# A recurrent kernel's four streams: the order of their cells is changed from alternating to pairwise

## The chip, the cores and the metric

The kernel runs on one core of one Trainium2 chip. The metric is the device time of one execution in microseconds (us), the median of several runs. The core has five engines that each follow their own list of instructions in order: TensorE (PE, with its weight loads shown apart as PEld), VectorE (DVE), ScalarE (ACT), GpSimd (POOL) and SyncE (SP), which here only issues DMAs. They wait for one another through semaphores.

## What is computed

The input x is 128 batches of 128 nodes with 128 features; adj is a 128 x 128 matrix. All is fp32.

```
h = relu(layernorm(x));  x = x + U @ (relu((U.T @ h) @ W1 + b1) @ W2 + b2)     # U: eigenvectors of a Laplacian of adj
h = relu(layernorm(x))
h = relu(adj @ (h @ Wg0 + bg0));  h = relu(adj @ (h @ Wg1 + bg1))
for p in 1..4:                         # one LSTM per window length p, 128 // p windows per batch
    run p LSTM steps over each window of p nodes; write the last hidden state to the window's last node
x = x + h
```

An LSTM step computes four gates i, f, g, o as sigmoid or tanh of x_t @ Wih.T + h @ Whh.T + bias, then c = f * c + i * g and h = o * tanh(c). The first step of a window has no previous h and c: it needs neither Whh nor the gate f.

## The kernel before

The kernel first finds the eigenvectors, then runs the first graph layer, then, from 524 us on, the second layer with the LSTMs. Only this last stage is touched. It is a loop of 8 iterations (ROUNDS), each over 16 batches: four streams i = 0..3 of four batches each. Each stream has its own two PSUM banks and its own SBUF buffers.

A stream does, in one iteration, the items LIN, ZED and CONV (the graph layer), then eleven cells c0 to c10, then TURN (turn back and add to x), and MIX of the next iteration. c0 and c1 are the two halves of p = 1; c2, c3 are the two steps of p = 2; c4 to c6 of p = 3; c7 to c10 of p = 4. The columns per gate are 256 for c0 to c3, 168 for c4 to c6, 128 for c7 to c10. In this text a *light* cell is the first step of a window (c0, c1, c2, c4, c7: three gates, three products), a *heavy* cell a later step (c3, c5, c6, c8, c9, c10: four gates, eight products, x first and then h). (2,c3) is cell c3 of stream 2.

One list, ORDER, says in which order the items are worked; TensorE, ScalarE and VectorE all loop over it (lines 958, 677 and 1696). It begins with LIN of the four streams, and streams 2 and 3 run one slot behind streams 0 and 1:

```
ORDER = [(LIN, i) for i in range(STREAMS)] + [(n, i) for slot in range(ZED, TURN + 1)
       for i, n in ((0, slot), (2, slot - 1), (1, slot), (3, slot - 1)) if n > LIN] + ...
```

What each engine does with a cell that stands at place k of the list:

- TensorE (lines 925 to 954). A light cell first waits until the hidden state of the same stream's previous cell is written (the first cell waits for CONV's result instead). A heavy cell first waits for the previous cell's tanh, issues the two x products of gates i and f (line 939), then waits for the previous hidden state (line 942) and issues the rest (lines 944, 949, 952). The semaphore for ScalarE is raised once, after the last product.
- ScalarE (lines 677 to 692). It waits for the cell's products, does the gates i, g and (heavy) f, then *the tanh of the item before it in the list* (`if waiting: cell_tanh`), then the gate o. The tanh of the cell at place k therefore stands behind the first gates of the cell at place k+1. If place k+1 holds no cell but CONV or TURN, the tanh comes at once. At c5, c6, c8 and c9 one normalization of the next iteration (line 635) follows.
- VectorE (lines 1696 to 1721). It does the cell state (light: one product, line 1651; heavy: lines 1654, 1655, 1657), and then the hidden state of the item before it in the list (line 1666, or 1668 for the last step of a window). The hidden state of place k therefore stands behind the cell state of place k+1.

A stream's next cell stands four places later, k+4, in the old order and in the new one. At the end of the list come MIX of the four streams (not in the last iteration) and TURN of streams 2 and 3. In iteration 0 VectorE also takes layer norm statistics (line 1619, four instructions per item) behind c3, c5 and c6 of each stream.

Of the kernel before, what the change touches and what calls it, by code (L numbers as in the profile page):

```python
# [28 lines left out]
STREAMS = 4  # L29
# [30 lines left out]
def build(nc, t_in, out):  # L60
    with ExitStack() as ctx:
# [79 lines left out]
        def per_stream(name):  # L141
# [12 lines left out]
        PARTS = sum(2 for _, j, _, _ in CELLS if j)  # L154
        MIX, LIN, ZED, CONV, CELL = range(5)
        TURN = CELL + len(CELLS)
        ORDER = [(LIN, i) for i in range(STREAMS)] + [(n, i) for slot in range(ZED, TURN + 1)
               for i, n in ((0, slot), (2, slot - 1), (1, slot), (3, slot - 1)) if n > LIN] + [(TURN + 1, i) for i in range(STREAMS)] + [(TURN, i) for i in (2, 3)]
        NORM_AT = [c for c, (p, j, _, _) in enumerate(CELLS) if p > 2 and j][:GB]
        adj_in = sem("adj_in")  # L160
        consts = sem("consts")
# [78 lines left out]
        pair = leaf3[LP, 17 * LEAF:19 * LEAF].rearrange("p (b r c) -> p b r c", r=2, c=2)  # L240
# [255 lines left out]
        def _(act):  # L496
# [175 lines left out]
            def second_layer(it, more):  # L672
# [3 lines left out]
                waiting = None  # L676
                for n, i in ORDER:
                    c = n - CELL
# [27 lines left out]
        def _(pe):  # L706
# [249 lines left out]
            def second_layer(it, more):  # L956

                for n, i in ORDER:
                    if n == LIN:
# [19 lines left out]
        def _(dve):  # L979
# [713 lines left out]
            def second_layer(it, more, extra=None):  # L1693

                waiting = None
                for n, i in ORDER:
                    if n == LIN:
# [54 lines left out]
```

## Time and profile before

| | before |
|---|---|
| median of 3 runs (lowest, highest) | 1262.68 us (1262.18, 1263.22) |
| the profiled execution: its time, its span | 1262.68 us, 1261.0 us |
| TensorE matmul busy, of the span | 1190.5 us, 94% |
| VectorE busy | 927.4 us, 74% |
| ScalarE busy | 905.1 us, 72% |
| GpSimd busy | 336.2 us, 27% |

The span is the time from the first to the last recorded instruction. Busy time adds up the recorded instructions of an engine; matmuls are pipelined, so one matmul's record overlaps the next, and the distance from start to start is its cost in a row of matmuls. One fp32 product shows as two matmul records.

### The profile page before, as it was taken

How to read it: one execution, taken by the hardware profiler on the slowest of the kernel's cores; microseconds unless marked ns; L12 is line 12 of the kernel's file. 1: busy time of each engine (PE TensorE's matmuls, PEld its weight loads, DVE VectorE, ACT ScalarE, POOL GpSimd, SP SyncE). 2: the span in 40 equal slices, each digit the busy share in tenths (PEclk: the TensorE clock that was granted, in tenths of full speed). 3: DMA queues.
4: the chain of work that ended last, by engine and by line, in shares of the span. 5: the costliest groups of instructions: out<-in, count | busy, mean ns of one | idle time of the engine just before them, and what ended most of it. 6: DMA issues, size and time to landing. Idle time of an engine off the chain costs nothing.

```text
span 1261.0 us, 26031 instructions
## 1 busy us (share of the span) xinstructions
PE 1190.5 (94%) x7973; PEld 1071.0 (85%) x7973; DVE 927.4 (74%) x4498; ACT 905.1 (72%) x3309; POOL 336.2 (27%) x1175
## 2 busy tenths in 40 slices
PE   9999999997663799999999999999999999999998
PEld 7888888876653688889889999999899899899898
DVE  8999999999999677757755755755745645656655
ACT  6788888877992022489579589589579579588676
POOL 0488888888888500000300000000000000000000
PEclk9999999998896899999999999999999999999999
DMA  9600000000000033000100100100100100000001
GB/s 263 157 2 2 2 2 3 2 1 1 1 1 1 1 101 100 1 1 2 34 0 0 34 0 0 34 0 0 33 0 0 33 0 8 25 0 17 17 1 34
DMA packets 43628, 28.83 MB, mean 23 GB/s; under 512 B 1520, under 2 KB 39440, under 8 KB 43536
## 3 DMA queue, kind: packets, MB, share of 16 engines
q1 hardware_dynamic: 43536, 27.81, 8.1%
q8 instruction: 33, 0.54, 0.2%
q14 instruction: 59, 0.48, 0.1%
HBM read 19.42 MB, written 8.39 MB: 22 GB/s over the span
## 4 chain that ended last, share of the span: by engine, by line
PE 50%; POOL 26%; issue 18%; DVE 3%; POOLq 1%; DMA 1%; ACT 0%; SPq 0%; DVEq 0%
PE bank L949 15%; PE bank L939 11%; PE bank L944 8%; PE bank L952 7%; POOL leaf L477 3%; PE bank L921 2%; POOL leaf L453 2%; PE bank L913 2%; POOL leaf L459 2%; PE bank L892 2%; PE bank L907 2%; POOL leaf L474 1%; POOL leaf L414 1%; POOL leaf L421 1%; PE bank L900 1%
## 5 line engine op out<-in xcount | busy, mean ns | idle before, releaser
L662 ACT ACTIVATE BIG<-bank,bias 128x128 f32<-128x128 f32 (+2 forms) x544 | 230.4, 423 | 125.7 <-PE bank L952 70.3
L949 PE MATMUL bank<-spare,wT 128*128 128x256 f32 (+2 forms) x1408 | 311.2, 321 | 0.0
L662 ACT ACTIVATE PV<-bank,bias 128x128 f32<-128x128 f32 (+2 forms) x704 | 303.9, 435 | 0.0
L949 PEld LDWEIGHTS bank<-spare,wT 128*128 128x128 f32 x1408 | 234.7, 191 | 13.2
L939 PE MATMUL bank<-spare,wT 128*128 128x128 f32 (+2 forms) x1088 | 222.2, 315 | 0.0
L1654 DVE TENSOR_TENSOR BIG<-BIG,PV 128x128 f32<-128x128 f32 (+2 forms) x192 | 62.9, 328 | 198.6 <-ACT BIG L662 198.6
L939 PEld LDWEIGHTS bank<-spare,wT 128*128 128x128 f32 x1088 | 170.2, 191 | 7.4
L952 PE MATMUL bank<-spare,wT 128*128 128x128 f32 (+2 forms) x768 | 169.7, 303 | 0.0
L670 ACT ACTIVATE spare<-spare 128x128 f32<-128x128 f32 (+2 forms) x352 | 134.3, 381 | 13.7 <-DVE spare L1657 10.4
L944 PE MATMUL bank<-spare,wT 128*128 128x128 f32 (+2 forms) x768 | 139.2, 304 | 0.0
L952 PEld LDWEIGHTS bank<-spare,wT 128*128 128x128 f32 x768 | 125.2, 191 | 3.3
L944 PEld LDWEIGHTS bank<-spare,wT 128*128 128x128 f32 x768 | 113.8, 191 | 5.1 <-DVE spare L1666 2.2
L1651 DVE TENSOR_TENSOR spare<-BIG,PV 128x256 f32<-128x256 f32 (+2 forms) x160 | 60.5, 378 | 71.2 <-ACT PV L662 71.2
L736 PE MATMUL bank<-base 128*128 128x256 f32 x252 | 85.4, 421 | 0.0
L643 ACT ACTIVATE PV<-bank,b 128x512 f32<-128x512 f32 x32 | 22.0, 687 | 85.5 <-PE bank L869 85.5
L1657 DVE TENSOR_TENSOR spare<-BIG 128x128 f32<-128x128 f32 (+2 forms) x192 | 62.9, 328 | 6.6
L738 PEld LDWEIGHTS bank<-A,base 128*128 128x128 f32 x254 | 37.7, 187 | 35.4 <-DVE A L1100 35.0
L635 ACT ACTIVATE ahead<-X,ln 128x128 f32 (+1 forms) x128 | 64.7, 517 | 0.0
L1655 DVE TENSOR_TENSOR BIG<-BIG,spare 128x128 f32<-128x128 f32 (+2 forms) x192 | 61.6, 321 | 0.0
L1666 DVE TENSOR_TENSOR spare<-PV,spare 128x128 f32<-128x128 f32 (+2 forms) x192 | 61.6, 321 | 0.0
L809 PE MATMUL bank<-base,ahead 128*128 128x128 f32 x128 | 24.1, 319 | 38.1 <-ACT ahead L604 21.7
L1668 DVE TENSOR_TENSOR spare<-PV,spare 128x256 f32<-128x256 f32 (+2 forms) x160 | 59.8, 374 | 0.4 <-ACT spare L670 0.4
(495 smaller groups left out, 2780.2 us busy)
## 6 DMA issues: line engine op xcount, KB each, us to landing
spare<-in_x SPq DMA_DIRECT2D x32, 256.0 KB, 3.9
out<-X SPq DMA_DIRECT2D x32, 256.0 KB, 2.3
spare<-in_L_gnn_Wih SPq DMA_DIRECT2D x4, 256.0 KB, 5.0
spare<-in_L_gnn_Whh SPq DMA_DIRECT2D x4, 256.0 KB, 4.1
W<-in_L_gnn_W SPq DMA_DIRECT2D x2, 64.0 KB, 3.1
Wg<-in_L_gnn_Wg SPq DMA_DIRECT2D x2, 64.0 KB, 2.7
adj<-in_adj SPq DMA_DIRECT2D x1, 64.0 KB, 1.8
X<-in_x SPq DMA_DIRECT2D x4, 0.5 KB, 17.8
```

Source lines behind the costliest of these rows:

```text
L635: ins = nc.scalar.activation(hs[i][:, b * D:(b + 1) * D], X[:, at, :].rearrange("p b d -> p (b d)"), ACT.Relu, bias=ln[:, 3, at], scale=ln ...
L662: last = nc.scalar.activation(gate_out[q][i][:, 0:T], gate(i, q, T), ACT.Tanh if q == GATE_G else ACT.Sigmoid, bias=bias[:, at:at + 1])
L670: nc.scalar.activation(tS[i][:, 0:T], cS[i][:, 0:T], ACT.Tanh).then_inc(tanh_ready[i], 1)
L736: nc.tensor.matmul(banks[0][:, 0:2 * N], x_wide, base[:, 0:2 * N], start=True, stop=True).then_inc(xb_ready, 1)
L939: last = nc.tensor.matmul(gate(i, q, T), wT[:, 0, p - 1, q * D:(q + 1) * D], xt, start=True, stop=(j == 0))
L944: last = nc.tensor.matmul(gate(i, q, T), wT[:, 1, p - 1, q * D:(q + 1) * D], hS[i][:, 0:T], start=False, stop=True)
L949: last = nc.tensor.matmul(gate(i, q, T), wT[:, 0, p - 1, q * D:(q + 1) * D], xt, start=True, stop=(j == 0))
L952: last = nc.tensor.matmul(gate(i, q, T), wT[:, 1, p - 1, q * D:(q + 1) * D], hS[i][:, 0:T], start=False, stop=True)
L1654: V.tensor_tensor(gI[i][:, 0:T], gI[i][:, 0:T], gG[i][:, 0:T], ALU.mult).then_inc(cell_part[i], 1)
L1655: V.tensor_tensor(gF[i][:, 0:T], gF[i][:, 0:T], cS[i][:, 0:T], ALU.mult).then_inc(cell_part[i], 1)
L1657: V.tensor_tensor(cS[i][:, 0:T], gI[i][:, 0:T], gF[i][:, 0:T], ALU.add).then_inc(cell_ready[i], 1)
L1666: V.tensor_tensor(hS[i][:, 0:T], gO[i][:, 0:T], tS[i][:, 0:T], ALU.mult).then_inc(hidden_ready[i], 1)
```

## The change

One line changes: within a slot, the two streams at the same cell now stand next to each other. The first and last parts of ORDER stay.

```diff
-        ORDER = [(LIN, i) for i in range(STREAMS)] + [(n, i) for slot in range(ZED, TURN + 1)
-               for i, n in ((0, slot), (2, slot - 1), (1, slot), (3, slot - 1)) if n > LIN] + [(TURN + 1, i) for i in range(STREAMS)] + [(TURN, i) for i in (2, 3)]
+        ORDER = [(LIN, i) for i in range(STREAMS)]             + [(n, i) for slot in range(ZED, TURN + 1) for pair, n in (((0, 1), slot), ((2, 3), slot - 1))
+               for i in pair if n > LIN] + [(TURN + 1, i) for i in range(STREAMS)] + [(TURN, i) for i in (2, 3)]
```

The slot of c3, as an example, was (0,c3), (2,c2), (1,c3), (3,c2) and is now (0,c3), (1,c3), (2,c2), (3,c2).

## Rows read from the trace of the kernel before

**Rows 1.** One stretch A:B: length, busy us (records) of PE, PEld, DVE, ACT, POOL, clock.

```profile
617.00:709.00 92.00, 91.95 (x628) 85.88 (x627) 55.40 (x160) 70.15 (x221) 0.00 (x0) 1.00 0.04 12
```

**Rows 2.** Chain that ended last, from 600 us: start, length, what.

```profile
796.13 3.57 PE bank L892 x32
...
887.66 3.57 PE bank L892 x32
```

**Rows 3.** Timelines of PE, then PEld, then ACT, slots of c2 and c3: start, length, work.

```profile
649.32 0.59 PE L939 MATMUL bank<-spare,wT 128*128 128x256 f32 x2
...
650.61 0.45 PE L939 MATMUL bank<-spare,wT 128*128 128x168 f32 x2
...
651.47 1.03 PE L939 MATMUL bank<-spare,wT 128*128 128x256 f32 x4
652.37 1.13 PE L944 MATMUL bank<-spare,wT 128*128 128x256 f32 x4
653.34 0.59 PE L949 MATMUL bank<-spare,wT 128*128 128x256 f32 x2
...
652.37 0.73 PEld L944 LDWEIGHTS bank<-spare,wT 128*128 128x128 f32 x4 [0.28 <-DVE spare L1666]
...
649.52 0.48 ACT L662 ACTIVATE BIG<-bank,bias 128x256 f32<-128x256 f32 x1 [1.48 <-PE bank L952]
```

**Rows 4.** Timeline of DVE there: hidden state of (2,c2).

```profile
651.89 0.42 DVE L1666 TENSOR_TENSOR spare<-PV,spare 128x256 f32<-128x256 f32 x1
```

**Rows 5.** Timelines of PE, then DVE, at the 168-column cells.

```profile
670.20 0.73 PE L939 MATMUL bank<-spare,wT 128*128 128x168 f32 x4
...
672.28 0.33 DVE L1668 TENSOR_TENSOR spare<-PV,spare 128x168 f32<-128x168 f32 x1
```

**Rows 6.** Timelines of PE, then DVE, at the 128-column cells; L900 is TURN.

```profile
677.71 0.39 PE L939 MATMUL bank<-spare,wT 128*128 128x128 f32 x2
...
678.38 0.74 PE L939 MATMUL bank<-spare,wT 128*128 128x168 f32 x4
...
699.87 0.64 PE L900 MATMUL bank<-base,spare 128*128 128x128 f32 x4
700.34 0.61 PE L939 MATMUL bank<-spare,wT 128*128 128x128 f32 x4
...
701.72 0.28 DVE L1668 TENSOR_TENSOR spare<-PV,spare 128x128 f32<-128x128 f32 x1
```

**Rows 7.** Timeline of PE: the last iteration's end.

```profile
1253.41 0.39 PE L952 MATMUL bank<-spare,wT 128*128 128x128 f32 x2
1254.12 0.74 PE L900 MATMUL bank<-base,spare 128*128 128x128 f32 x4 [0.33 <-DVE spare L1668]
1256.29 0.75 PE L900 MATMUL bank<-base,spare 128*128 128x128 f32 x4 [1.42 <-DVE spare L1668]
```

**Rows 8.** Timelines of PE and ACT: light cells of 256 columns, CONV (L921).

```profile
629.86 1.05 PE L921 MATMUL bank<-adjT,spare 128*128 128x128 f32 x8
630.75 0.60 PE L939 MATMUL bank<-spare,wT 128*128 128x256 f32 x2
...
639.82 0.59 PE L939 MATMUL bank<-spare,wT 128*128 128x256 f32 x2
...
633.55 0.47 ACT L662 ACTIVATE BIG<-bank,bias 128x256 f32<-128x256 f32 x1
...
634.94 0.48 ACT L662 ACTIVATE BIG<-bank,bias 128x256 f32<-128x256 f32 x1
```

**Rows 9.** Timeline of DVE: two hidden states there; statistics of iteration 0.

```profile
634.76 0.42 DVE L1668 TENSOR_TENSOR spare<-PV,spare 128x256 f32<-128x256 f32 x1
...
638.96 0.42 DVE L1668 TENSOR_TENSOR spare<-PV,spare 128x256 f32<-128x256 f32 x1
...
554.12 0.86 DVE L1619 BATCH_NORM_STATS2 stats<-X 128x6 f32<-128x128 f32 x4
```

**Rows 10.** A stretch before the stage, at the lower clock (columns as in Rows 1).

```profile
410.00:415.00 5.00, 5.00 (x25) 4.94 (x25) 4.52 (x21) 0.00 (x0) 4.74 (x11) 0.50 0.00 0
```

## The prediction

> **What bounds the kernel now.** I read the page first (the table above): TensorE is busy for 94% of the span, the other engines for at most 74%. Then the stretches: in the second iteration of the stage TensorE is busy for 91.95 of 92.00 us at a granted clock of 1.00, ScalarE for 70.15, VectorE for 55.40 [rows 1]. Then the chain: MIX begins at 796.13 and at 887.66, so an iteration takes 91.53 us, and the steps of the chain there are TensorE's [rows 2]. In the steady iterations the other engines are always just in time, and a new order can take from TensorE at most the little that it loses now. What matters is how close each handover is, so I read the timelines of the engines side by side at the cells [rows 3 to 9]. The reader is to see the distance from the end of an item on TensorE to the hidden state that its neighbour in the list needs.
>
> **The rule of a handover.** The change adds and removes no instruction. It moves waits. The hidden state of the cell at place k comes behind the first gates (ScalarE) and the cell state (VectorE) of place k+1. So I take as *need* the time from TensorE's end of k+1 to the moment at which TensorE can go on with the stream's cell at k+4, and as *cover* what TensorE has to do meanwhile: the items k+2 and k+3, and, if k+4 is heavy, its x products of i and f.
>
> Need if k+1 is heavy:
> - 256 columns: the item behind (1,c3) starts at 649.32, so (1,c3) ends there; ScalarE starts at 649.52 [rows 3] and the hidden state of the item before it ends at 651.89 + 0.42 = 652.31 [rows 4]: 2.99 us. The waiting weight load starts at 652.37 [rows 3], 0.06 later. The first products after a real wait take longer: four transposes 0.74 to 0.75 us instead of 0.64 [rows 6, 7], so 0.11 more. Need 3.16.
> - 168 columns: 670.20 to 672.28 + 0.33 = 672.61 [rows 5], 2.41 + 0.17 = 2.58.
> - 128 columns: 699.87 to 701.72 + 0.28 = 702.00 [rows 6], 2.13 + 0.17 = 2.30.
>
> Need if k+1 is light, 256 columns: 0.20 to ScalarE's start, then from ScalarE's start at 633.55 [rows 8] to the hidden state's end at 634.76 + 0.42 = 635.18 [rows 9] 1.63, plus 0.17: 2.00.
>
> Costs of the items on TensorE: a light cell has six matmul records, a heavy one sixteen. 256 columns: 650.61 - 649.32 = 1.29 light [rows 3], so 3.44 heavy, 0.86 for the x products of i and f (four records). 168 columns: 651.47 - 650.61 = 0.86 light [rows 3], 2.29 heavy, 0.57. 128 columns: 678.38 - 677.71 = 0.67 light [rows 6], 1.79 heavy, 0.45. CONV 630.75 - 629.86 = 0.89 [rows 8]. TURN 700.34 - 699.87 = 0.47 [rows 6].
>
> The rule can be tested on the old order. (2,c2) is followed by (1,c3), (3,c2), (0,c4), (2,c3): cover 1.29 + 0.86 + 0.86 = 3.01 against 3.16, so 0.15 should be lost. The trace has the x products at 651.47, the h products at 652.37 and the next at 653.34: 0.90 and 0.97 where 0.86 each is free of loss, 0.04 + 0.11 = 0.15 [rows 3]. In the old order a heavy item's neighbours are of the other kind, and this is the only loss among the cells of a steady iteration.
>
> **The new order, place by place.** Both streams of a pair now stand at the same kind of cell. The first stream's hidden state stands behind a heavy item, and what follows are two items of the other pair, which may be short. With k+1 the second of the pair:
>
> - (0,c1), behind (1,c0), CONV, CONV: cover 1.78, need 2.00, loss 0.22. In the old order CONV stood next to each c0, and the tanh came at once.
> - (0,c4), behind (1,c3), (2,c2), (3,c2): 2.58 against 3.16, loss 0.58.
> - (0,c6), behind (1,c5), (2,c4), (3,c4): 0.86 + 0.86 + 0.57 = 2.29 against 2.58, loss 0.29.
> - (2,c6), behind (3,c5), (0,c7), (1,c7): 0.67 + 0.67 + 0.57 = 1.91 against 2.58, loss 0.67.
> - (0,c9), behind (1,c8), (2,c7), (3,c7): 1.34 + 0.45 = 1.79 against 2.30, loss 0.51.
> - (2,c10), behind (3,c9), (0,TURN), (1,TURN): 0.94 + 0.45 = 1.39 against 2.30, loss 0.91.
> - Removed: the 0.15 at (2,c3), which now stands behind two light cells.
>
> All other places where k+1 is heavy have at least one heavy item and more behind it; the tightest are (3,c7) (1.79 + 0.67 = 2.46 against 2.30) and (1,TURN) (1.79 + 0.47 = 2.26 against 2.30, in both orders, so no change). Sum 3.18 - 0.15 = 3.03 us per iteration, 8 x 3.03 = 24.2.
>
> Costed at nothing: the run of eight light cells from (0,c1) to (3,c1). There ScalarE needs 634.94 - 633.55 = 1.39 per cell and TensorE 1.29, so the lead shrinks by 0.10 per cell [rows 8]. At its end now (3,c1) starts at 639.82 [rows 8] and its hidden state is there at 638.96 + 0.42 = 639.38 [rows 9], with 0.17 for the handover 0.27 to spare. The run has the same eight cells in both orders. If that cover were gone, some tenths per iteration would be added. What is queued behind a late hidden state on VectorE is the next cell state, which has slack as TensorE waits too.
>
> Iteration 0 has more: four statistics instructions, 0.86 us [rows 9], stand on VectorE between the hidden states of (0,c3) and (1,c3). The need of (1,c4) grows to about 2.99 + 0.86 + 0.34 + 0.42 + 0.17 = 4.8, with 0.34 and 0.42 for one more VectorE instruction and the hidden state, against 1.29 + 1.29 + 0.58 + 0.86 = 4.0. I take 0.8 once.
>
> The end: (3,c10) is TensorE's last cell, its last two records start at 1253.41 and cost 0.22. The two TURNs lose 1254.12 - 1253.63 = 0.49 and 1256.29 - 1254.12 - 0.48 = 1.69, and about 0.1 in restarts, 2.3 together [rows 7]. In the new order the first of them waits the need of 2.30 and the second finds its data almost there. No change.
>
> Sum 24.2 + 0.8 = 25.0. The profiled execution took 1262.68 us, 1.7 us more than its span, and is the median run: 1262.7 + 25.0 = **1287.7, I say 1287.5 us**, 2.0% slower.
>
> **A rule against it.** The Trainium skill, page "Perfetto Trace Analysis", section "Identifying the Most-Contended Engine", says that matmul busy time is no good measure of TensorE's headroom and that the weight loads' busy share is to be used. By it TensorE would have 92.00 - 85.88 = 6.1 us per iteration free, more than the 3.0 of new waits, and the sum would be near 0. The trace disagrees at one place at least, where 0.15 us of lateness moved the following products by 0.15.
>
> **Rivals.**
> - *The waits are absorbed* by slack that the matmul rows hide, as weight loads idle for 6.1 us per iteration [rows 1]. Against it: the loss at (2,c3) was passed on in full. Time 1262.7.
> - *The needs are shorter.* Where TensorE stands still, ScalarE and VectorE may hand over sooner, and the restart may be hidden. With 0.17 less in each of six waits 8 x 1.0 = 8 us go: 1279.
> - *Faster, through the end of the list.* (0,TURN) and (1,TURN) now come before (2,c10) and (3,c10), so VectorE's additions to X are out of the way when the last hidden states come, and the 2.3 us at the end [rows 7] shrink, with the 8 x 0.15 of (2,c3). At most 3.5 us: 1259.2. It decides only if the six new waits together cost under 0.4 per iteration; against it stand six covers below their needs.
> - *The clock falls.* With many short waits TensorE's granted clock could drop to 1.2 GHz, as in the stretch at 410 us with 0.50 [rows 10]. 5 us at half clock cost 2.5 us of work; once per iteration 20 us: 1307.5. Against it: the clock is 1.00 in the iterations shown. The Trainium skill's page "TensorE: Matmul & The Clock Gate", section "A second HAM failure mode: psum-queue depth-cycling", describes such a fall through frequent short idles between groups of matmuls; no run shows it here yet.
> - *The light run breaks:* its spare 0.27 goes and ScalarE becomes the bound there, 8 x 0.5: 1291.5.
>
> **How the numbers follow.** Forecast 0.80, shorter needs 0.08, light run 0.05, clock 0.03, absorbed 0.03, faster 0.01. The unknown is mostly the restart and the handover, 0.17 in each of six waits (8 us down) and the light run (4 us up). The range 1279 to 1293 holds the forecast, the shorter needs and the light run. About 0.2% is what a measurement of this kernel can tell from no change. Faster 0.01, within 0.2% 0.03, slower 0.96.
>
> **What the changed profile would show.** An iteration of about 94.5 us from MIX to MIX; waits of TensorE for VectorE's hidden states at the six places with about the sizes given, none at (2,c3); iteration 0 longer by one more us; instruction counts and mean times as before; clock 1.00. The forecast is wrong if TensorE's rows at those places stand back to back, if new waits appear within the light run, or if the clock falls.

## The result and the profile after

The changed kernel takes 1286.37 us (median of 4 runs, 1285.43 to 1286.99), the kernel before in the same session 1262.43 us (4 runs, 1261.81 to 1263.22): 23.9 us more. The ratio, taken over more runs than these eight, is 1.0186 with a 95% interval of 1.0175 to 1.0199; 0.001 of a ratio is 1.26 us. The forecast was 1287.5 us, 25.0 us more. All these runs and those below are in the same fast state, except one of the six runs with six cells early, which took 1287.75 us at a mean granted clock of 0.956 for 0.975 and is left out of its ratio.

| | before | after |
|---|---|---|
| the profiled execution: its time, its span | 1262.68, 1261.0 us | 1288.18, 1286.4 us |
| instructions | 26031 | 26031 |
| one steady iteration, from MIX to MIX | 91.53 us | 94.46 us |
| iteration 0, from its first LIN to the next iteration's | 93.03 us | 95.83 us |
| the last iteration, from its first LIN to the end | 94.33 us | 97.48 us |
| from the first LIN to the end | 736.9 us | 760.4 us |

The first line of the page after:

```profile
PE 1206.5 (94%) x7973; PEld 1074.1 (83%) x7973; DVE 929.1 (72%) x4498; ACT 903.5 (70%) x3309; POOL 338.0 (26%) x1175
```

One stretch of 94 us, with the columns of [rows 1]:

```profile
717.00:811.00 94.00, 93.06 (x624) 85.95 (x623) 53.97 (x156) 70.10 (x221) 0.00 (x0) 1.00 0.04 11
```

The instruction counts of the program are the same, and so are ScalarE's busy time (70.10 for 70.15 us) and the clock of 1.00; the iteration is longer. TensorE is idle for 0.94 us of the 94.00, where it was idle for 0.05 of 92.00, although 2.93 us are lost. Busy time hides the rest: the record before a wait runs on into it (by 0.17 us before (0,c4): 749.16 + 1.03 = 750.19, and the products are due at 750.02), and the record behind it lasts longer (0.55 for 0.45). The chain that ended last, in the place of [rows 2]:

```profile
806.74 3.57 PE bank L892 x32
...
901.20 3.57 PE bank L892 x32
```

901.20 - 806.74 = 94.46 us. Where the 2.93 us of an iteration are lost is seen in TensorE's timeline. The rows are from the iteration before this one, as the iterations repeat; they answer to [rows 3], [rows 5] and [rows 6]. A row gives start, length, engine, line and what it does; a note in brackets is idle time before it and who ended it.

```profile
728.18 1.95 PE L921 MATMUL bank<-adjT,spare 128*128 128x128 f32 x16
730.07 0.70 PE L939 MATMUL bank<-spare,wT 128*128 128x256 f32 x2
730.60 0.59 PE L949 MATMUL bank<-spare,wT 128*128 128x256 f32 x2
...
748.73 0.59 PE L939 MATMUL bank<-spare,wT 128*128 128x256 f32 x2
...
750.49 0.55 PE L939 MATMUL bank<-spare,wT 128*128 128x168 f32 x2 [0.30 <-DVE spare L1668]
750.88 0.73 PE L949 MATMUL bank<-spare,wT 128*128 128x168 f32 x4
...
765.48 0.73 PE L939 MATMUL bank<-spare,wT 128*128 128x168 f32 x4
766.23 0.84 PE L944 MATMUL bank<-spare,wT 128*128 128x168 f32 x4
766.90 0.45 PE L949 MATMUL bank<-spare,wT 128*128 128x168 f32 x2
...
775.55 0.39 PE L939 MATMUL bank<-spare,wT 128*128 128x128 f32 x2
...
776.35 0.84 PE L939 MATMUL bank<-spare,wT 128*128 128x168 f32 x4
777.34 0.84 PE L944 MATMUL bank<-spare,wT 128*128 128x168 f32 x4 [0.16 <-DVE spare L1666]
778.02 0.45 PE L949 MATMUL bank<-spare,wT 128*128 128x168 f32 x2
...
786.35 0.71 PE L939 MATMUL bank<-spare,wT 128*128 128x128 f32 x4
787.20 0.71 PE L944 MATMUL bank<-spare,wT 128*128 128x128 f32 x4
787.75 0.39 PE L949 MATMUL bank<-spare,wT 128*128 128x128 f32 x2
...
801.15 1.16 PE L900 MATMUL bank<-base,spare 128*128 128x128 f32 x8
802.49 0.71 PE L939 MATMUL bank<-spare,wT 128*128 128x128 f32 x4 [0.18 <-ACT spare L670]
803.34 0.71 PE L944 MATMUL bank<-spare,wT 128*128 128x128 f32 x4
803.89 0.39 PE L949 MATMUL bank<-spare,wT 128*128 128x128 f32 x2
```

The reader is to take the distance from start to start and subtract the cost without a wait. An idle note in brackets stands at only three of the six places and shows a part of the loss. So, at the second place, (3,c2) starts at 748.73 and (0,c4) at 750.49, 1.76 for 1.29: 0.47; its first two records then take 0.39 for 0.28: 0.11 for the restart.

| waiting cell | foretold | read |
|---|---|---|
| (0,c1) | 0.22 | (730.07 - 728.18 - 1.78) + (0.53 - 0.43) = 0.21 |
| (0,c4) | 0.58 | 0.47 + 0.11 = 0.58 |
| (0,c6) | 0.29 | (0.75 - 0.57) + (0.67 - 0.57) = 0.28 |
| (2,c6) | 0.67 | (0.80 - 0.67) + (0.99 - 0.57) + (0.68 - 0.57) = 0.66 |
| (0,c9) | 0.51 | (0.85 - 0.45) + (0.55 - 0.45) = 0.50 |
| (2,c10) | 0.91 | (1.34 - 0.94) + (0.85 - 0.45) + (0.55 - 0.45) = 0.90 |
| sum | 3.18 | 3.13 |

With the 0.15 removed at (2,c3), 2.98 by the reading, 2.93 by the iteration. The other 0.05 was there before: (1,TURN) took 0.04 longer than (0,TURN) in the old order too (702.64 - 702.13 = 0.51 for the 0.47 of [rows 6]), and the reading counts it into (2,c10), whose two TURNs it put at 0.94. (2,c6) and (2,c10) wait twice, first for the tanh of their previous cell and then for its hidden state.

### The profile page after: what moved, and what is told of

Its sections match the earlier page's. It is cut to its first block, busy times and chain, and to the rows that moved or that the text cites. A ratio compares the mean times of both kernels' runs of the same rounds, so it can differ in the third digit from the quotient of the medians.

```text
span 1286.4 us, 26031 instructions
## 1 busy us (share of the span) xinstructions
PE 1206.5 (94%) x7973; PEld 1074.1 (83%) x7973; DVE 929.1 (72%) x4498; ACT 903.5 (70%) x3309; POOL 338.0 (26%) x1175
## 4 chain that ended last, share of the span: by engine, by line
PE 60%; POOL 26%; DVE 6%; issue 5%; ACT 2%; ACTq 0%; DVEq 0%; POOLq 0%
PE bank L949 15%; PE bank L939 11%; PE bank L944 9%; PE bank L952 8%; POOL leaf L477 3%; PE bank L869 2%; PE bank L921 2%; PE bank L913 2%; PE bank L877 2%; PE bank L907 2%; PE bank L884 2%; PE bank L892 2%; POOL leaf L453 2%; POOL leaf L459 2%; ACT BIG L662 1%
## 5 line engine op out<-in xcount | busy, mean ns | idle before, releaser
L662 ACT ACTIVATE BIG<-bank,bias 128x128 f32<-128x128 f32 (+2 forms) x544 | 227.3, 418 | 160.8 <-PE bank L952 101.5
L662 ACT ACTIVATE PV<-bank,bias 128x256 f32<-128x256 f32 (+2 forms) x704 | 302.6, 432 | 0.0
L939 PE MATMUL bank<-spare,wT 128*128 128x128 f32 (+2 forms) x1088 | 226.4, 319 | 4.1 <-DVE spare L1668 2.7
L952 PE MATMUL bank<-spare,wT 128*128 128x128 f32 (+2 forms) x768 | 169.7, 303 | 0.0
L944 PE MATMUL bank<-spare,wT 128*128 128x128 f32 (+2 forms) x768 | 141.7, 307 | 3.7 <-DVE spare L1666 1.2
L670 ACT ACTIVATE spare<-spare 128x256 f32<-128x256 f32 (+2 forms) x352 | 133.3, 379 | 4.2 <-DVE spare L1657 3.9
```

The lines of the kernel that those rows point to most:

```text
L662: last = nc.scalar.activation(gate_out[q][i][:, 0:T], gate(i, q, T), ACT.Tanh if q == GATE_G else ACT.Sigmoid, bias=bias[:, at:at + 1])
L670: nc.scalar.activation(tS[i][:, 0:T], cS[i][:, 0:T], ACT.Tanh).then_inc(tanh_ready[i], 1)
L939: last = nc.tensor.matmul(gate(i, q, T), wT[:, 0, p - 1, q * D:(q + 1) * D], xt, start=True, stop=(j == 0))
L944: last = nc.tensor.matmul(gate(i, q, T), wT[:, 1, p - 1, q * D:(q + 1) * D], hS[i][:, 0:T], start=False, stop=True)
L952: last = nc.tensor.matmul(gate(i, q, T), wT[:, 1, p - 1, q * D:(q + 1) * D], hS[i][:, 0:T], start=False, stop=True)
```

## The experiments

Theory (handover): TensorE waits because the tanh and hidden state of one stream of a pair stand behind its partner's cell. Rival 1 (bursts): two equal cells in a row overload ScalarE or VectorE. Rival 2: the new order costs TensorE itself time, by banks or operands. The ratios below are to the kernel before on the same chip, in brackets the 95% interval; iterations are read from MIX to MIX in each run's chain, and "the stage" is the time from the first LIN to the end. The interval of a ratio is 1 to 2 us to either side, so the iteration is the finer measure. Line numbers differ by a few from run to run.

**First four runs: hidden states out of the queue.** The edit, on the pairwise order, with a list that differs from run to run. Its entries are (cell, stream), so (3, 0) is (0,c3) of this text:

```diff
+        EARLY = [(0, 0), (3, 0), (5, 0), (5, 2), (8, 0), (9, 2)]
...
                 for n, i in ORDER:                 # ScalarE
                     c = n - CELL
+                    if waiting in EARLY:
+                        cell_tanh(it, *waiting)
+                        waiting = None
                     if n == LIN:
...
                 for n, i in ORDER:                 # VectorE
+                    if waiting in EARLY:
+                        hidden(it, *waiting)
+                        waiting = None
                     if n == LIN:
```

Six cells early. Expected:

> The pairwise order, but the tanh (ScalarE) and the hidden state (VectorE) of the six cells (0,c0), (0,c3), (0,c5), (2,c5), (0,c8), (2,c9) are done before the partner's item instead of behind its first gates and cell state. Theory (handover): the 3.18 us per iteration of the six waits go; the partner streams, which stand next in line, may now wait some tenths, up to 0.5 together. 8 x 2.7 to 8 x 3.2 less than 1286.4: 1261 to 1265, TensorE's iteration 91.5 to 92.1 us. Rival 1 (two equal cells in a row overload ScalarE and VectorE in bursts): the work is the same, and two engines now also wait for each other at six places, so 1286 or more. Rival 2 (the new order costs TensorE itself time, by banks or operands): no change, 1286.

Measured: ratio 1.0032 (1.0018 to 1.0045), 4.0 us over the kernel before; iteration 891.67 - 799.74 = 91.93 us.

Some 20 of 24 us are gone with nothing changed but the place of six tanh and six hidden states in their engines' queues. Both rivals fall. The iteration is within what was expected; the time, 1262.4 + 4.0 = 1266.4 us on the scale of the expectation, is 1.4 us above its range. Iteration 0 and the last take 0.9 more each than before (93.91 and 95.18 us for 93.03 and 94.33), and the partner streams inherit waits: (1,c1) 0.17, (1,c4) 0.28, (2,c3) 0.08. The one at (1,c4), in TensorE's timeline:

```profile
837.47 0.45 PE L943 MATMUL bank<-spare,wT 128*128 128x168 f32 x2
...
838.50 0.55 PE L943 MATMUL bank<-spare,wT 128*128 128x168 f32 x2
838.89 0.73 PE L953 MATMUL bank<-spare,wT 128*128 128x168 f32 x4
```

and in VectorE's, (2,c2)'s cell state and then (1,c3)'s hidden state:

```profile
837.45 0.42 DVE L1655 TENSOR_TENSOR spare<-BIG,PV 128x256 f32<-128x256 f32 x1
838.02 0.43 DVE L1672 TENSOR_TENSOR spare<-PV,spare 128x256 f32<-128x256 f32 x1
```

(0,c4) starts at 837.47 and (1,c4) 1.03 us later instead of 0.86: 0.17 and 0.11 for the restart. It waits for (1,c3)'s hidden state, ready at 838.45.

One cell early, (2,c9). Expected:

> The same at one place, (2,c9) alone. Theory: the wait of (2,c10), 0.91 us by the prediction's rule, goes in each of 8 iterations, nothing takes its place as (3,c10) has more behind it: 7.3 less than 1286.4, 1279. Both rivals: no change, 1286.

Measured: ratio 1.0145 (1.0128 to 1.0162), iteration 93.60 to 93.61 us, 0.85 less than the pairwise order's, where 0.91 was expected; the 0.05 of (1,TURN) stays. The stage is 760.4 - 754.5 = 5.9 us shorter, and by the ratios the time is 0.0041 or 5.2 us less, for 7.3 expected. Nothing comes back at the neighbours in a steady iteration; the rest is missing because iteration 0 gains only 0.17 (95.66 us) and the last 0.61. Why iteration 0 gains so little is told further down.

One cell early, (0,c3). Expected:

> The same at one place, (0,c3) alone. Theory: (0,c4) loses its wait of 0.58 us, but then TensorE comes to (1,c4) sooner, whose hidden state comes at its old time: behind (2,c2)'s, with cover 1.29 + 0.86. Its need, from the end of (2,c2), is set by the end of (1,c3)'s cell state 2.65 us after (1,c3) ended, two more VectorE instructions of 0.34 and 0.42 and 0.17 for the handover, 3.6, against 1.29 + 1.29 + 0.86 = 3.4 of cover from the end of (1,c3). So 0.2 to 0.3 comes back: 8 x 0.3 = 2.4 less, 1284. If the waits are independent of each other, 8 x 0.58 = 4.6 less, 1281.8. Both rivals: no change.

Measured: ratio 1.0182 (1.0165 to 1.0199), not to be told from the pairwise order by time. The iteration is 94.25 us, 0.21 less, and the stage 1.6 us shorter, for 2.4 expected. A wait of 0.58 was worth 0.21: 0.27 came back at (1,c4), and 0.08 at (2,c3):

```profile
842.35 0.45 PE L943 MATMUL bank<-spare,wT 128*128 128x168 f32 x2
...
843.37 0.55 PE L943 MATMUL bank<-spare,wT 128*128 128x168 f32 x2
843.76 0.73 PE L953 MATMUL bank<-spare,wT 128*128 128x168 f32 x4
844.33 1.11 PE L943 MATMUL bank<-spare,wT 128*128 128x256 f32 x4
845.27 1.03 PE L948 MATMUL bank<-spare,wT 128*128 128x256 f32 x4
```

(0,c4) to (1,c4) takes 1.02 for 0.86, and the restart 0.39 for 0.28; the x products of (2,c3) take 0.94 for 0.86. The waits are not independent of each other where both streams of a pair are close to late.

Twelve cells early. Expected:

> The pairwise order with twelve cells early: the six of the first run and (1,c0), (2,c2), (2,c3), (0,c6), (1,c6), (2,c6). Theory: what the partner streams inherited in the first run shrinks as well; a little less time than there, 1262 to 1264. If ScalarE blocks its queue by waiting early for VectorE, the time goes up instead, towards 1270. Both rivals: 1286 or more.

Measured: ratio 1.0021 (1.0012 to 1.0031), 2.7 us over the kernel before, iteration 91.68 us. On the scale of the expectation that is 1265.1 us, 1.1 above its range; the direction is as foretold, and ScalarE's early waiting does no harm.

**Two runs: the same added load in both orders.** The edit puts small activations before chosen tanh; nothing reads what they write. DOSE was 2 for each of the six cells early in the first run. Each added activation waits for the one before it to be complete; a pair puts the tanh back by 0.36 us (for (0,c3), from the third gate's start to the tanh 841.30 to 842.01, where it was 748.37 to 748.72 without the load).

```diff
                     if waiting:
+                        for _ in range(DOSE.get(waiting, 0)):
+                            spent += 1
+                            act.wait_ge(tables, it * PER + spent)
+                            nc.scalar.activation(act_scratch[:], ln[:, 2, 0:1], ACT.Sigmoid).then_inc(tables, 1)
                         cell_tanh(it, *waiting)
```

In the pairwise order. Expected:

> The pairwise order with two small ScalarE instructions more (one column each, 0.20 us, 0.40 together) before the deferred tanh of each of the six cells: 48 places, 19 us of ScalarE work in all. Theory: where the tanh itself ends the need (128 columns and the light cell, where VectorE has little before the hidden state) nearly all of 0.4 comes through, at 256 columns, where VectorE's cell state of the partner ends last, nothing: (0,c1) 0.4, (0,c9), (2,c10), (0,c6), (2,c6) 0.1 to 0.2 each, (0,c4) 0: 0.6 per iteration, 8 x 0.6 = 5 more than the pairwise kernel, 23.9 + 5 = 29 over the kernel before. Rival (ScalarE's load in bursts sets the pace): all of 0.4 at all places, 19 more. Rival (TensorE alone): 0 more.

Measured: ratio 1.0212 (1.0195 to 1.0229), 0.0026 or 3.3 us over the pairwise order; iteration 94.88 us, 0.42 more, for 0.6 expected. Of 19 us added work 3.4 came through by the trace. Three of the six places, (0,c1), (0,c4) and (2,c10):

```profile
820.82 1.95 PE L928 MATMUL bank<-adjT,spare 128*128 128x128 f32 x16
823.00 0.70 PE L946 MATMUL bank<-spare,wT 128*128 128x256 f32 x2 [0.24 <-DVE spare L1675]
...
842.10 1.03 PE L956 MATMUL bank<-spare,wT 128*128 128x256 f32 x4
843.42 0.55 PE L946 MATMUL bank<-spare,wT 128*128 128x168 f32 x2 [0.29 <-DVE spare L1675]
...
894.20 1.15 PE L907 MATMUL bank<-base,spare 128*128 128x128 f32 x8
895.86 0.71 PE L946 MATMUL bank<-spare,wT 128*128 128x128 f32 x4 [0.51 <-ACT spare L672]
896.41 0.70 PE L951 MATMUL bank<-spare,wT 128*128 128x128 f32 x4
896.94 0.39 PE L956 MATMUL bank<-spare,wT 128*128 128x128 f32 x2
```

(0,c1): 2.18 for 1.78, 0.40 instead of 0.11, so 0.3 came through. (0,c4): 1.32 for 0.86, 0.46 lost before the restart as without the load (0.47). (2,c10): it now waits 0.72 instead of 0.40 for the tanh, but no longer for the hidden state, and loses 0.90 in all, as without the load. (0,c6), (2,c6) and (0,c9) also lose what they lost before, within 0.01, where 0.1 to 0.2 each had been expected; the last 0.12 is lost at the neighbours (1,c4), 0.07, and (2,c3), 0.05. So behind a partner's heavy cell VectorE's part ends last and the tanh has slack. At 128 columns too: from the first of VectorE's steps for (3,c9) to the hidden state of (2,c9) it is 896.05 - 895.32 = 0.73 us with the load and 803.00 - 802.27 = 0.73 without. Behind a light cell the tanh is the late one.

In the old order. Expected:

> The same added instructions before the same six tanh in the old order. Theory: there the six places have spare cover, (0,c9) the least; 0 to 0.1 per iteration, at most 1 us over the kernel before. Rival (load in bursts): the added work counts in both orders alike, so as much as in the pairwise order.

Measured: ratio 0.9999 (0.999 to 1.0009), iteration 91.55 us, 0.02 more. The same 19 us of ScalarE work cost next to nothing there: ScalarE's load is not what the pairwise order pays for.

**One run: the cover costed at nothing.** DOSE was 3 for (0,c1) alone, in the run of light cells [rows 8, 9]. Expected:

> The pairwise order with three such instructions (0.6 us) before the tanh of (0,c1) alone, in the run of eight light cells that the prediction costed at nothing with 0.27 to spare at its end. Theory: ScalarE is the slower engine in that run, so the delay stays until its end, and 0.6 - 0.27 = 0.33 come through per iteration: 8 x 0.33 = 2.6 over the pairwise kernel, 26.5 over the kernel before. If the spare is larger than worked out: 0. If there is no spare: 4.8.

Measured: ratio 1.0205 (1.0188 to 1.0222), 2.4 us over the pairwise order; iteration 94.73 us, 0.27 more, 8 x 0.27 = 2.2. The loss is at the last three cells of the run, (1,c2), (2,c1) and (3,c1), as 0.07, 0.10 and 0.10. The three activations put the tanh back by 0.57 us (828.05 for 827.48), so the spare was 0.57 - 0.27 = 0.30, for 0.27 worked out.

**Three runs: a version faster than both.** The old order, with (2,c2), (3,c6) and (1,c10) early. Expected:

> The old alternating order with the tanh and the hidden state of (2,c2), (3,c6) and (1,c10) done early. Theory: the only loss among the cells of the old order, 0.15 us per iteration at (2,c3), goes: 8 x 0.15 = 1.2, and one wait of the first iteration with it: 1 to 1.6 us faster than the kernel before, 0.1%. If the handover is not what (2,c3) waits for: no change.

Measured: ratio 0.9988 (0.9979 to 0.9997), iteration 91.35 us, 0.18 less: the 0.15 of (2,c3) and the 0.04 of (1,TURN). (2,c3) goes on without a loss, 0.86 from the x to the h products:

```profile
833.86 1.03 PE L943 MATMUL bank<-spare,wT 128*128 128x256 f32 x4
834.72 1.03 PE L948 MATMUL bank<-spare,wT 128*128 128x256 f32 x4
```

Streams 2 and 3 exchanged, with three cells early. The list is (2, 3), (6, 2), (10, 1), that is (3,c2), (2,c6) and (1,c10); the expectation calls the first of them (2,c3):

```diff
-               for i, n in ((0, slot), (2, slot - 1), (1, slot), (3, slot - 1)) if n > LIN] + ... + [(TURN, i) for i in (2, 3)]
+               for i, n in ((0, slot), (3, slot - 1), (1, slot), (2, slot - 1)) if n > LIN] + ... + [(TURN, i) for i in (3, 2)]
```

Expected:

> The alternating order with streams 2 and 3 exchanged within a slot, (0, slot), (3, slot - 1), (1, slot), (2, slot - 1), and the tanh and hidden state of (2,c3), (2,c6) and (1,c10) early. Theory: alternation keeps the covers of the old order; stream 2 now begins behind (1,c0) instead of before it, so ZED and CONV of the second pair follow later and their waits for VectorE (some 0.2 per iteration) shrink too: 1.5 to 2.5 us faster than the kernel before. If the order among alternating streams does not matter: as the run with three early cells.

Measured: ratio 0.9985 (0.9976 to 0.9994), not to be told from the run before. The total is in the expected range, but by other gains than those named: the steady iteration is 91.35 us in both. Iteration 0 is shorter (91.36 for 92.86 us), where the last TURN now waits for nothing, and the last is longer (95.08 for 94.15), where the stores queue in another order than the sums become ready.

The last edit lets SyncE's loop over the stores run in the order 0, 1, 3, 2. Expected:

> The exchanged alternating order of the run before, with SyncE's list of stores in the same order, stream 3 before stream 2. In that run's last iteration SyncE issued stream 2's store at 1253.53 and stream 3's at 1254.16, though stream 3's sum had been there since 1252.40. Theory: stream 3's store then leaves early and stream 2's is the last alone, 0.6 us less: 2.5 us faster than the kernel before, ratio 0.998. If the end is set by the last store's landing alone whatever is queued before it: as the run before, 0.9985.

Measured: ratio 0.9973 (0.9964 to 0.9982), 1259.89 us for 1263.16. The last iteration is 94.27 us, 0.81 less than in the run before. It is faster than both kernels; its interval still meets that of the run before.

## Why the prediction was right, and the step that missed

The mechanism and the sizes of its six waits in a steady iteration stand; iteration 0 does not. Point by point:

- *TensorE has nothing to give back in the old order.* Yes; with the old order's own losses removed an iteration is 0.18 us shorter, 0.1%.
- *Need and cover, six waits, 3.18 per iteration.* The places read 3.13, each within 0.01. That the cause is the place in the queues of ScalarE and VectorE was shown by moving just these instructions.
- *0.15 removed at (2,c3).* (2,c3) has no wait among the rows of the changed kernel.
- *The eight light cells at nothing.* Yes, they had 0.30 to spare.
- *What ends the need.* The need was taken from rows as a whole, so it held without saying which engine ends it. The added load showed that behind a heavy cell it is VectorE's part; the expectation had it that at 168 and 128 columns the tanh counts too, which it does not.
- *Iteration 0: the six waits and 0.8 once.* This step missed, twice. Iteration 0 grew by 95.83 - 93.03 = 2.80, not by 3.03 + 0.8 = 3.8. First, the wait at (1,c4) is there, but 0.58 for the 0.8 foretold:

```profile
559.87 0.55 PE L939 MATMUL bank<-spare,wT 128*128 128x168 f32 x2 [0.30 <-DVE spare L1668]
560.25 0.73 PE L949 MATMUL bank<-spare,wT 128*128 128x168 f32 x4
...
561.31 0.55 PE L939 MATMUL bank<-spare,wT 128*128 128x168 f32 x2 [0.32 <-DVE spare L1668]
561.70 0.73 PE L949 MATMUL bank<-spare,wT 128*128 128x168 f32 x4
```

(0,c4) to (1,c4) takes 1.44, of which 0.86 and (0,c4)'s restart of 0.10 are accounted for: 0.48, plus 0.10 for its own restart. Second, the wait at (2,c10), 0.90 in iteration 0 too, hardly counts there, as it falls into a wait that the kernel before had already and that the prediction did not list. In iteration 0 VectorE's list holds, behind the cell state of (3,c10), six more instructions that finish the layer norm statistics (lines 1180 to 1185). They wait for one long instruction of GpSimd (line 492), and the hidden state of (3,c10), which the last TURN needs, stands behind them. GpSimd, VectorE and TensorE in the kernel before:

```profile
603.16 10.58 POOL L492 TENSOR_TENSOR ln<-ln,half 128x64 f32<-128x64 f32 x1 [173.79 <-DVE ln L1175]
613.84 0.55 DVE L1180 RECIPROCAL ln<-ln 128x64 f32<-128x64 f32 x1 [0.81 <-POOL ln L492]
616.51 0.75 PE L900 MATMUL bank<-base,spare 128*128 128x128 f32 x4 [1.20 <-DVE spare L1668]
```

and in the changed kernel:

```profile
607.75 10.58 POOL L492 TENSOR_TENSOR ln<-ln,half 128x64 f32<-128x64 f32 x1 [176.60 <-DVE ln L1175]
618.60 0.55 DVE L1180 RECIPROCAL ln<-ln 128x64 f32<-128x64 f32 x1
621.26 0.74 PE L900 MATMUL bank<-base,spare 128*128 128x128 f32 x4 [0.51 <-DVE spare L1668]
```

From GpSimd's start to the last TURN it is 13.35 us before and 13.51 after, 0.16 more, although (2,c10) waits 0.90 in between: while TensorE waited there, GpSimd's instruction ran on, and VectorE no longer waited for it. So 0.74 of the 0.90 was absorbed, and 2.98 + 0.58 - 0.74 = 2.82, for 2.80 measured. The run with (2,c9) alone early is the test: without the wait at (2,c10), VectorE waits for GpSimd again and the last TURN for VectorE, and iteration 0 is only 0.17 shorter.

```profile
618.94 0.55 DVE L1184 RECIPROCAL ln<-ln 128x64 f32<-128x64 f32 x1 [0.61 <-POOL ln L493]
621.61 0.74 PE L904 MATMUL bank<-base,spare 128*128 128x128 f32 x4 [1.21 <-DVE spare L1672]
```

- *The end, no change.* Nearly. The last iteration takes 97.48 us for 94.33, 3.15 more, where 3.03 were expected: 2.93 until the end of (3,c10) and 0.22 from there (7.55 us for 7.33). The two waits of [rows 7] have become one:

```profile
1281.09 1.23 PE L900 MATMUL bank<-base,spare 128*128 128x128 f32 x8 [2.03 <-DVE spare L1668]
```

The last two records of (3,c10) start at 1278.67 and cost 0.22, so the TURN comes 1281.09 - 1278.89 = 2.20 later; with 0.1 for the restart that is the need of 2.30, as foretold.

- *The sum.* From the first LIN to the end the stage grew by 760.4 - 736.9 = 23.5 us; 25.0 were forecast. 1.0 of the difference is iteration 0; in each of the six steady iterations the loss is 0.10 less than forecast, half of it the 0.05 of (1,TURN) counted twice, and the last takes 0.12 more. The spans of the profiled executions differ by 25.4, as the untouched part before the stage took 2.0 more there (first LIN at 526.02 for 524.07); over all traces of this study the first LIN lies between 522.7 and 526.5, which no change explains. So that the profiled execution took 1288.18 us, close to the forecast, is luck.
- *The absorbed waits and the rule of the weight loads.* The weight loads are idle for 8.1 of 94.00 us now, for 6.1 of 92.00 before, and in a steady iteration the waits were paid in full. Where waits were absorbed, in iteration 0, it was by another wait. The weight loads' busy share, by which the Trainium skill, page "Perfetto Trace Analysis", section "Identifying the Most-Contended Engine", judges TensorE's headroom beside the rate of useful work, would have left room for them; here the measurement decides, and TensorE had none.
- *The clock.* It stays at 1.00 in the stretch, with waits at six places per 94 us. The fall that the Trainium skill describes (page "TensorE: Matmul & The Clock Gate", section "A second HAM failure mode: psum-queue depth-cycling") does not show in this trace.

## What to carry to other kernels

Where engines work one list in order and finish an item's tail behind the next item's head, alternate long and short items, or take the tail out of the queue; for each item compare the time until its result is there with what the bound engine still has to do. Read the cost of a wait from start to start on that engine, not from its idle time. A removed wait is worth its length only where the next consumer is not late too: one of 0.58 was worth 0.21. And before new waits are added up, list the waits that the bound engine has already: 0.74 of a new wait of 0.90 went into an old one.

## What was not expected of the hardware

The restart of TensorE after a wait costs 0.10 to 0.11 us beyond the wait, with products of 128, 168 and 256 columns alike. In a cell that waits for the tanh and again for the hidden state, as (2,c10), only the last restart adds to the loss, as the first is over before the second wait ends. With six waiting cells that is 0.6 of 2.93 us per iteration, a fifth of the loss. The three late cells in the run of light ones lost 0.07, 0.10 and 0.10, hardly more than a restart each.
